# Layer 2's last round handed over in groups of blocks, and the first matrix blocks loaded in the stage before

### What does this kernel compute?

```python
def layer2(x, src, dst, edge_weight):          # w: softmax of edge_weight over each dst
    for _ in range(3):
        x = segment_sum(w[:, None] * x[src], dst, num_segments=n)
    return x
x = layernorm(x + layer2(x, ...), axis=-1)
# layer 3
hs, hd = h[src], h[dst]
eh_new = 0.8 * eh + 0.2 * (hs * hd @ W_ue)
m1 = relu(hs @ W_node1 + b_node1) @ W_node2
m2 = relu(eh_new @ W_edge1 + b_edge1) @ W_edge2
agg = segment_sum(tanh(m1 * m2 @ W_comb), dst, num_segments=n)
x = layernorm(x + agg + h)
...
```

### Which lines change?

The stage that made layer 3's table is gone, and so are layer 2's separate residual and layer norm. In the last of the three rounds ScalarE copies finished blocks into one of two group buffers; when seven are there, VectorE adds the residual and normalizes them, TensorE turns the group (with plain products against the identity), multiplies it with the two weight matrices in three stages set between the dense products of the following blocks, and the finished table rows are stored. Six groups are handed over so in the course of the round, the seventh behind its last product. Layer 3's small weights are loaded at the start of layer 2. The dense loop is cut otherwise: 8 blocks, two turns of 14, and 13 blocks in each round (before: eight turns of 6, and one). The buffers for matrix blocks are allocated ahead of the stage that ends layer 1, and that stage asks for the first two blocks.

```diff
+HEAD, BODY, LOOPS = GROUP + 1, 2 * GROUP, 2
+LN_AT = GROUP
+STORE_AT = GROUP + 4
...
+def dense_blocks():
+    return ((0, HEAD, None), (HEAD, BODY, LOOPS), (HEAD + BODY * LOOPS, BLOCKS - HEAD - BODY * LOOPS, None))
+def dense_load(nc, m, sp, block, slot):
+    at = block * (8 * P)
+    rows = m.d_adj[at:at + 8 * P, :] if isinstance(block, int) else m.d_adj[bass.ds(at, 8 * P), :]
+    sp.dma_start(m.adj[:, slot, :].rearrange("p (g c) -> p g c", g=8),
+                 rows.rearrange("(g p) c -> p g c", p=P)).then_inc(m.adj_came[slot], 16)
 def dense_rounds(nc, m):
...
+        mean, var, dev = (sb(n, [P, GROUP]) for n in ("mean", "var", "dev"))
+        b1 = sb("b_node1", [H, 1])
+        tables = [m.xs, m.acc[:, 0:HALF], m.acc[:, HALF:2 * HALF]]
+        part, sq = m.ewS[:, 0:GD], m.ewS[:, GD:2 * GD]
+        w1, w2, e1 = m.ewS[0:D, 2 * GD:2 * GD + H], m.ewS[:, 2 * GD + H:2 * GD + 2 * H], m.ewS[0:D, 2 * GD + 2 * H:2 * GD + 3 * H]
+        xT, e1pad = m.binS[0:D, 0:GROUP * P], m.binS[:, GROUP * P:(GROUP + 1) * P]
+        r, ueT = m.ew2S[:, 0:GROUP * P], m.ew2S[0:D, GROUP * P:(GROUP + 1) * P]
+        y = [m.scoreS[:, g * GD:(g + 1) * GD] for g in range(2)]
+        out = m.weightS[:, 0:GROUP * (D + H)].rearrange("p (b w) -> p b w", w=D + H)
...
+        halves = ((0, 4), (4, GROUP))
+        bank = lambda n: m.ps[0][n % 2]
...
+        def stretch(eng, body, before=None):
             for r in range(ROUNDS):
                 if r and before:
                     before(r)
+                for lo, count, turns in dense_blocks():
+                    if turns is None:
+                        for b in range(lo, lo + count):
+                            body(r, b, None)
+                    else:
+                        with eng.Fori(0, turns) as i:
+                            for b in range(lo, lo + count):
+                                body(r, b, i)
+        def group_at(r, b, i, offset):
+            if r < ROUNDS - 1 or b < offset or (b - offset) % GROUP:
+                return None
+            first = (b - offset) // GROUP
+            return first if i is None else i * (BODY // GROUP) + first
...
+            def load(r, b, i):
+                after = b + 2
+                if after < BLOCKS or r < ROUNDS - 1:
+                    sp.wait_ge(s_laid, done(number(r, b, i)))
+                    at = after % BLOCKS if i is None else i * BODY + after
+                    dense_load(nc, m, sp, at, (r * BLOCKS + b) % 2)
+                g = group_at(r, b, i, STORE_AT)
+                if g is not None:
+                    store(g)
+            def store(g):
+                sp.wait_ge(s_o, g + 1)
+                at = g * GROUP * P
+                rows = m.table3[at:at + GROUP * P, :] if isinstance(g, int) else m.table3[bass.ds(at, GROUP * P), :]
+                sp.dma_start(rows.rearrange("(b p) w -> p b w", p=P), out).then_inc(s_st, 16)
...
+            sp.wait_ge(s_zero, 1)
+            sp.dma_start(e1pad[0:D, :], m.L3_gnn_W_edge1).then_inc(s_in, 16)
+            sp.dma_start(ueT[:, D:P], m.ueT).then_inc(s_in, 16)
+            stretch(nc.sync, load)
+            store(BLOCKS // GROUP - 1)
+            sp.wait_ge(s_st, 16 * (BLOCKS // GROUP + 1))
...
+                if r == 0 and b == 2:
+                    v.wait_ge(s_mixed, 1)
+                    nc.vector.tensor_scalar(m.wmix[:, :], m.ps[1][3][:, 0:H], 0.2, None, ALU.mult).then_inc(s_v, 1)
+                    v.wait_ge(s_v, 1)
+                    nc.vector.scalar_tensor_tensor(m.wmix[:, :], e1pad, 0.8, m.wmix[:, :], ALU.mult, ALU.add)
+                for offset, stage in ((LN_AT, normalize), (LN_AT + 2, copy_turned), (LN_AT + 4, copy_rows)):
+                    g = group_at(r, b, i, offset)
+                    if g is not None:
+                        stage(g, (b - offset) // GROUP)
+            def normalize(g, first):
+                ours = y[first % 2]
+                wide = lambda t: t.rearrange("p (b d) -> p b d", d=D)
+                step = Ticks(s_v, g, 7)
+                step.n = 1
+                then = lambda ins: v.wait_ge(s_v, step(ins))
+                v.wait_ge(s_copied, done(g * GROUP + ((ROUNDS - 1) * BLOCKS + GROUP - 1)))
+                then(nc.vector.tensor_tensor(ours, ours, cols(m.xs, g), ALU.add))
+                then(nc.vector.tensor_reduce(mean[:, :], wide(ours), AX.X, ALU.add))
+                then(nc.vector.tensor_scalar(mean[:, :], mean[:, :], 1.0 / D, None, ALU.mult))
+                then(nc.vector.tensor_tensor(wide(ours), wide(ours), bc_last(mean[:, :], D), ALU.subtract))
+                then(nc.vector.tensor_tensor(sq, ours, ours, ALU.mult))
+                then(nc.vector.tensor_reduce(var[:, :], wide(sq), AX.X, ALU.add))
+                nc.vector.tensor_scalar(var[:, :], var[:, :], 1.0 / D, 1e-5, ALU.mult, ALU.add).then_inc(s_arg, 1)
+                v.wait_ge(s_dev, g + 1)
+                then(nc.vector.reciprocal(dev[:, :], dev[:, :]))
+                v.wait_ge(s_xs, g + 1)
+                nc.vector.tensor_tensor(wide(part), wide(ours), bc_last(dev[:, :], D), ALU.mult).then_inc(s_ln, 1)
+            def copy_turned(g, first):
+                v.wait_ge(s_t, g + 1)
+                nc.vector.tensor_copy(xT[:, 0:4 * P], m.ps[1][0][0:D, :])
+                nc.vector.tensor_copy(xT[:, 4 * P:GROUP * P], m.ps[1][1][0:D, 0:3 * P]).then_inc(s_xT, 1)
+            def copy_rows(g, first):
+                v.wait_ge(s_m, g + 2)
+                v.wait_ge(s_st, g * 16 + 16)
+                nc.vector.tensor_copy(out[:, :, 0:D], part.rearrange("p (b d) -> p b d", d=D))
+                nc.vector.tensor_copy(out[:, 0:4, D:D + H], m.ps[1][0][:, :].rearrange("p (b d) -> p b d", d=H))
+                nc.vector.tensor_copy(out[:, 4:GROUP, D:D + H],
+                                      m.ps[1][1][:, 0:3 * P].rearrange("p (b d) -> p b d", d=H)).then_inc(s_o, 1)
+            nc.vector.memset(e1pad, 0.0)
+            nc.vector.memset(ueT, 0.0).then_inc(s_zero, 1)
             v.sem_inc(s_laid, CREDIT)
-            each_block(nc.vector, lay)
+            v.sem_inc(s_st, 16)
+            stretch(nc.vector, lay)
+            last = BLOCKS // GROUP - 1
+            normalize(last, last)
+            copy_turned(last, last)
+            v.wait_ge(s_sum, done(ROUNDS * BLOCKS - 1))
+            v.wait_ge(s_xs, last + 2)
+            nc.vector.tensor_copy(node_view(m.xb)[:, :, 0:D], node_view(m.xs, D))
+            copy_rows(last, last)
...
+                if r == 0 and b == 0:
+                    pe.wait_ge(s_in, 16 * 9)
+                    nc.tensor.matmul(m.ps[1][3][:, 0:H], ueT, e1, start=True, stop=True).then_inc(s_mixed, 1)
+                for offset, stage in ((LN_AT, turn), (LN_AT + 1, hidden), (LN_AT + 2, table_rows)):
+                    g = group_at(r, b, i, offset)
+                    if g is not None:
+                        stage(g)
+            def turn(g):
+                pe.wait_ge(s_ln, g + 1)
+                if not isinstance(g, int) or g:
+                    pe.wait_ge(s_o, g)
+                for k in range(GROUP):
+                    last = nc.tensor.matmul(m.ps[1][k // 4][0:D, k % 4 * P:(k % 4 + 1) * P],
+                                            part[:, k * D:(k + 1) * D], m.ident[:, :], start=True, stop=True)
+                last.then_inc(s_t, 1)
+            def hidden(g):
+                pe.wait_ge(s_xT, g + 1)
+                for c, (lo, hi) in enumerate(halves):
+                    last = nc.tensor.matmul(m.ps[1][2 + c][:, 0:(hi - lo) * P], w1, xT[:, lo * P:hi * P],
+                                            start=True, stop=True)
+                last.then_inc(s_h, 1)
+            def table_rows(g):
+                pe.wait_ge(s_r, g + 1)
+                for k in range(GROUP):
+                    last = nc.tensor.matmul(m.ps[1][k // 4][:, k % 4 * H:(k % 4 + 1) * H], r_(k), w2,
+                                            start=True, stop=True)
+                last.then_inc(s_m, 1)
+            r_ = lambda k: r[:, k * P:(k + 1) * P]
+            pe.sem_inc(s_m, 1)
+            stretch(nc.tensor, product, lambda r: pe.wait_ge(s_copied, done(r * BLOCKS - 1)))
+            for stage in (turn, hidden, table_rows):
+                stage(BLOCKS // GROUP - 1)
...
+                    into = y[b // GROUP % 2][:, b % GROUP * D:(b % GROUP + 1) * D]
+                nc.scalar.copy(into, bank(first)[:, 0:D]).then_inc(s_copied, 1)
+                for offset, stage in ((LN_AT - 1, keep), (LN_AT + 1, relu)):
+                    g = group_at(r, b, i, offset)
+                    if g is not None:
+                        stage(g)
+            def keep(g):
+                act.wait_ge(s_arg, g + 1)
+                nc.scalar.activation(dev[:, :], var[:, :], ACT.Sqrt).then_inc(s_dev, 1)
+                act.wait_ge(s_ln, g + 1)
+                nc.scalar.copy(cols(m.xs, g), part).then_inc(s_xs, 1)
+            def relu(g):
+                act.wait_ge(s_h, g + 1)
```

(147 more changed lines are left out.)

### What does the profiler show before the change?

One profiled execution on the slowest core, in us unless ns is written; L12 is line 12 of the kernel. 1 busy time (PEld: TensorE's weight loads), 2 busy tenths in 40 slices (PEclk: granted clock), 3 DMA queues, 4 the chain that ended last, 5 costly groups with the idle time before them and its releaser, 6 DMA issues. The chain is left out here.

```text
span 9729.1 us, 237356 instructions
## 1 busy us (share of the span) xinstructions
PE 8057.4 (83%) x57804; PEld 7452.2 (77%) x57909; DVE 6714.5 (69%) x21650; ACT 2805.8 (29%) x9022; POOL 5351.9 (55%) x5451
## 2 busy tenths in 40 slices
PE   0499898888757777777748879999996999999998
PEld 0388888888646666666647769999995999999997
DVE  6677777777778989888969943333333777777776
ACT  0255555555423333333312210000001333333332
POOL 0377777777547777777746610000001777777775
PEclk9777777777679999999979989999997999999999
DMA  2211111111157777777744447777772555555554
GB/s 92 95 49 49 49 49 49 49 49 49 35 167 243 243 244 246 242 243 245 243 140 118 118 176 294 291 293 295 294 294 80 127 127 124 125 125 125 124 125 95
DMA packets 1223981, 1512.74 MB, mean 155 GB/s; under 512 B 625943, under 2 KB 840905, under 8 KB 1223019
## 3 DMA queue, kind: packets, MB, share of 16 engines
q1 hardware_dynamic: 974941, 1157.17, 36.1%
q0 software_dynamic: 189072, 284.89, 12.8%
q10 hardware_dynamic: 59904, 69.89, 2.1%
HBM read 1080.92 MB, written 430.32 MB: 155 GB/s over the span
## 5 line engine op out<-in xcount | busy, mean ns | idle before, releaser
L941 POOL DMA_INDIRECT l3rows<-table,l3idx x1664 | 1603.9, 964 | 2411.2 <-ACT l3columns L924 1851.4
L941 POOL DMA_INDIRECT l0rows<-x,l0idx x1664 | 1719.0, 1033 | 577.5 <-issue 507.0
L1690 POOL DMA_INDIRECT node_rows<-table,l1idx x1664 | 1616.6, 971 | 716.7 <-issue 509.2
L1626 PE MATMUL psum<-l1place_rows,l1lane_rows 128*128 128x196 f32 x6656 | 1509.7, 374 | 0.0
L1536 DVE TENSOR_SCALAR l1lane_rows<-iota,l1columns 128x128 f32<-128x128 f32 x3328 | 1189.0, 357 | 187.7 <-PE psum L1626 184.5
L1626 PEld LDWEIGHTS psum<-l1place_rows,l1lane_rows 128*128 128x128 f32 x6656 | 1149.3, 205 | 99.7 <-issue 25.2
L1537 DVE TENSOR_SCALAR l1place_rows<-l1codes,l1columns 128x196 f32<-128x196 f32 x3328 | 1087.8, 327 | 0.0
L1671 ACT COPY acc<-psum 128x392 f32 x1664 | 717.8, 491 | 1096.2 <-PE psum L1626 985.8
L897 DVE TENSOR_TENSOR acc<-acc,psum 128x128 f32 (+1 forms) x3328 | 843.9, 254 | 226.9 <-PE psum L2061 5.2
L1169 PE MATMUL psum<-l0values,l0onehot 128*128 128x128 f32 x3328 | 707.4, 380 | 186.8 <-DVE l0values L1111 186.5
L1624 PE MATMUL psum<-l1zeros 128*128 128x1 bf16 x1664 | 289.0, 174 | 605.5 <-DVE l1place_rows L1537 317.9
(11 more groups left out here) (388 smaller groups left out, 16454.3 us busy)
## 6 DMA issues: line engine op xcount, KB each, us to landing
dr_adj<-d_adj SPq DMA_DIRECT2D x147, 3136.0 KB
d_adj<-acc SPq DMA_DIRECT2D x832, 392.0 KB
d_rows<-node_rows ACTq DMA_DIRECT2D x416, 164.0 KB
l1s_rows<-d_rows SPq DMA_DIRECT2D x416, 164.0 KB
l0dist<-d_ew SPq DMA_DIRECT2D x416, 128.0 KB
l1dst_all<-d_dst SPq DMA_DIRECT2D x104, 512.0 KB
l3dst_all<-d_dst SPq DMA_DIRECT2D x416, 128.0 KB
l3pre<-ea SPq DMA_DIRECT2D x1664, 32.0 KB
```

Of the source, the lines that this page charges most:

```text
L941: nc.gpsimd.indirect_dma_start(g[:, q, k, 0:cols], None, table, bass.IndirectOffsetOnAxis(ap=idx[:, q, k:k + 1], axis=0)).then_inc(gathere ...
L1626: last = nc.tensor.matmul(m.psum[:, bass.ds(up_to(at[2 + k], 5 * 512 + WCOLS), WCOLS)], lane[:, e, k, :], spot[:, e, k, :], start=False, s ...
L1690: nc.gpsimd.indirect_dma_start(rows[:, q, k, 0:D + 2], None, m.table1, bass.IndirectOffsetOnAxis(ap=idx[:, h, at:at + 1], axis=0)).then_in ...
```

### How fast was the old version?

| | us |
|---|---|
| time, median of 3 runs | 9681.78 (9681.64 to 9688.48) |
| time of the profiled execution | 9730.94 |
| span of the profiled execution | 9729.1 |
| TensorE busy in the span | 8057.4 (83%) |
| VectorE busy in the span | 6714.5 (69%) |
| first dense matrix block laid out from | 5733.43 |
| last dense block copied out at | 7348.92 |
| first gather of layer 3's edge loop at | 7479.09 |

### Did it help?

New time over old: 0.9934, so faster.

The changed kernel takes 9619.93 us (median of six runs, 9608.78 to 9630.79), the kernel before 9681.71 us on the same chip (9676.94 to 9689.19): a ratio of 0.9934, 95% interval 0.9921 to 0.9947, so 61.8 us less. The forecast was 9598 us with a range of 9580 to 9622: the time lies inside, at its upper end, and the gain is three quarters of the 83 us that were summed.

A forecast was written before the change was run, and what follows sets the result against it. The prediction took TensorE to bound the last dense round, 534.39 of 535 us busy. It summed 10.5 and 107 us off and 34 us on to 83 us less, 9598 us, range 9580 to 9622.

The forecast's parts named there:

- The end: From the last dense block's copy to layer 3's first gather: 130.2 us falls to about 23.5 us, 107 us off.
- The start: Ahead of the dense rounds' first layout: VectorE's idle 12.06 us falls to about 1.5 us, 10.5 us off.
- The early groups' price: In the last dense round: six groups' products add 29 us to full TensorE, bubbles at 18 inserted stages 5 us.
- VectorE in time: In the last round: a 4.5 us normalization ahead of a layout ends at about 8.5 us, next block still in time.
- the way to the other side: Dense loop: TensorE awaits instructions or layouts come late, 0.7 us a block, giving back 103 us, 9701 us; chance slower 0.03.

### Why the prediction held its range, and where its sum missed

**The main cause.** The kernel became 61.8 us faster because the time between the last dense block and layer 3's first gather fell from 130.2 to 25.4 us: layer 2's norm and six of the seven groups of table rows left that path, on which the engines worked one after another. With the 10.7 us that the early loads save, 115.5 us came off the path. 53.8 us of it were given back inside the dense rounds, in two parts: 31.9 us for the six groups' products, which now stand in a full TensorE, and 21.9 us for a loop too long to be kept. With the loop written out straight the rounds lost 31.9 us only, and the kernel was 87.1 us faster than before.

**The end, forecast 107 us off.** Measured 104.8. The reading was: one group's chain is what stays, 23.5 us from rows of before; it took 25.4. The turn, now plain products against the identity, took 3.25 us in 14 instructions in place of 1.75 us in 7, both at a granted clock of 0.50.

**The start, forecast 10.5 us off.** Measured 10.7. VectorE had stood idle for 12.06 us ahead of the first layout; 1.40 are left. With those two loads put back alone it was 11.2 us again, 9.8 more.

**The early groups' price, forecast 34 us.** Measured 31.9. The term was 29 us of products, scaled from the old stage's matmul time to full clock, and 5 us for idle gaps at the inserted stages. That the forecast came so near is partly luck. The matmul time that was scaled, 63.19 us, holds 8.6 us of layer 3's edge loop; the old stage alone has 59.1 us for seven groups at a granted clock of 0.54, which makes an estimate of 4.6 us a group at 1.00. On the other side its turn had 7 instructions a group, and the plain products that replace it have 14: 1.5 us more at clock 0.50, so 0.75 us at 1.00 by estimate. Together that is about 5.3 us, and by the distances of the block copies a group costs 5.2. The gaps, priced at 5 us, do not show: outside the loop's jump TensorE does not stop in the last round.

**VectorE in time, as forecast.** Normalizing a group takes 4.8 us, and no block of the last round outside the loop's jump is longer than its own products explain: TensorE never waits for a layout there.

**The step that failed** is the sum's silence on the loop. That the longer unrolled body could make TensorE wait for instructions was named, but only as the way to the other side, priced at 0.7 us for each of 147 blocks and left out of the sum. The cost is real and sits elsewhere: nothing per block, and 6 to 10 us at each jump back, three in all, 21.9 us. In each, TensorE idles about 4.2 us while one 16 KB packet of instructions arrives. In the first two rounds the granted clock is then 0.81 and 0.87 over one block, which costs 2.5 and 1.7 us more; in the third TensorE stops once more, for 1.8 us, around a second packet. The kernel before with this cut of the loop alone was 17.1 us slower, 22.2 us by the trace of the rounds; with a body of 12 blocks and nothing else changed it was 53.9 us slower, with nine such gaps; with no loop in the changed kernel there were none. In the rounds the instruction queue moved 16 packets with the body of 6, and 129 with the body of 12: the short body is fetched once and kept, the long one at every turn.

The Trainium skill, in the page "Runtime: NRT & Kernel Launch", section "Instruction fetch mechanics", states that TensorE's instruction memory holds 2048 instructions, that it is filled in blocks of 16 KiB or 256 instructions, and that a taken branch whose target is not in the current window of two pages forces a fetch before execution goes on. By that an estimate: 115 packets for 147 straight blocks are 200 instructions a block (115 x 256 / 147), so 6 blocks are 1,200, 12 are 2,400 and 14 are 2,800. The traces agree on each side of 2048: no gap at 6, gaps at 12 and 14. With the window they do not agree: two pages of 256 are 512 instructions, so by it each jump over the body of 6 would have to fetch too; behind the first turns of each round none did, and the measurement decides. The section also says that in straight code the next page is fetched while the current one runs, mostly hidden; here the 115 packets of the straight code cost nothing that the trace shows.

What stays open: how much of the 4.2 us is due to matrix loads that are in flight at the jump. The DMA engines were busy for a share of 0.57 in the first round's stop and of 1.03 in the third's first, and the two lasted 4.17 and 4.16 us, so little speaks for it; but no run has such a jump without loads.

### What carries over to other kernels?

Work that stands alone behind a long loop can be moved into the loop group by group even if the loop's engine is full: it then pays its own products (5.2 us a group here) and no longer the time that a group took with the engines one after another (some 13 us in the old stage). When a loop is cut anew for such a hand-over, count what its body becomes in TensorE's instructions: a body that was kept may turn into one that is fetched at every turn. Here straight code then beat a few long turns, by 21.9 us in the rounds, and the body of 6 of the kernel before had no such cost; a short body with the hand-over was not run. A stop for instructions is told from one for a late input by what the stopped instruction reads, and by a packet of the instruction queue that falls into the stop.

### What did the runs show of the hardware?

A jump back over a body of 12 or 14 blocks stops TensorE for 4.2 to 5.1 us, with one 16 KB packet of the instruction queue in each stop, and the granted clock averages 0.72 to 0.87 over the block behind it; the jump costs 6 to 8 us in a stage without other work; with a body of 6 blocks seven jumps a round cost nothing, and behind the first turn of the loop no packet came. Straight code of 147 blocks, 1.88 MB of instructions beside 470 MB of matrix blocks, cost nothing either.
